# Four layers over 32 tiles: one elementwise step fewer, a merged maximum, another instruction order, other dummy work on TensorE

## The chip, the cores and the metric

The kernel runs on one core of one Trainium2 chip. The metric is the device time of one execution in microseconds, the median of three runs.

## The reference

The input is 32 tiles of 128 rows with 128 features, and a context tile for each. Four layers follow one another, each behind a layer norm and added to x (cut to what matters):

```python
x = x + _L0_xattn_ref(_layernorm(x), ctx, ctx, W_q, W_k, W_v, W_o)   # stage a: 16 heads of 8, rotary
x = x + _L0_ffn_ref(_layernorm(x), norm_w, wq, keys, down, up)       # stage b: product-key experts
x = x + _L1_xattn_ref(_layernorm(x), ctx, Wq, bq, Wk, ...)           # stage c: heads with strides 1, 2, 4, 8
x = x + _L1_ffn_ref(_layernorm(x), rhs)                              # stage d: rows rounded to 8 bits

# stage a, each head:  attn = softmax(scores);  out = attn @ V
# stage b, 8 heads: top 16 of s1[i] + s2[j] over 32 x 32 pairs choose experts;
#   out = sum(gelu(x_norm . down[expert]) * relu(score) * up[expert])
# stage d:
lhs_scale = maximum(max(abs(lhs), axis=2), 1e-12) / 127
q_lhs = clip(round(lhs / lhs_scale), -127, 127)
acc = q_lhs @ q_rhs        # then scaled back by lhs_scale * rhs_scale
```

## The kernel before

One tile is 128 rows on the 128 partitions. The tiles go through stages a, b, c and d in a pipeline written by hand: in one step of the loop the engines work on tiles s to s - 8 at different stages. TensorE (PE) does the products and transposes, VectorE (DVE) the maxima, the top-k, the masking of 1024 expert scores for each of 8 heads, and the additions; ScalarE (ACT) does exponentials, Gelu and copies out of PSUM; GpSimd (POOL) makes seven of the eight sums of 1024 pair scores. Each engine has its own list of pieces, run strictly in the order written; semaphores tie the lists together. All eight PSUM banks are reused by many pieces, and `freed` makes a piece wait for the last reader of its bank. The first five steps are written out piece by piece, with dummy transposes (`warm`) on TensorE; the rest, the last eight steps too, is one loop. In stage d a row is scaled and a large constant added so that it is rounded (`scaled_d`), then held to plus or minus 127 (`bounded_d`), then transposed.

Of the kernel before, what the change touches and what calls it, by code (L numbers as in the profile page):

```python
# [76 lines left out]
def build(nc, x, ctxt, wq0, wk0, wv0, wo0, norm_w, subq, keys, down, up,  # L77
# [36 lines left out]
    with ExitStack() as stack:  # L114
# [94 lines left out]
        d_yc = sb("d_yc", [P, 2, P])  # L209
# [11 lines left out]
        rows_a_at, proj_a_at, values_a_at = B0[:, 0:2 * P], M0[:, :], PT[:, 0:P]  # L221
        scores_a_at = (SC[:, 0:512], SC[:, 512:1024], M0[:, :], M1[:, :])
        weights_a_at, heads_a_at, back_a_at = (PT, B0, M0, B0), PT, B0
        out_rows_a_at, out_a_at = PT[:, 0:P], M1[:, 0:P]
        rows_b_at, sim_at, ffn_at = M0[:, 0:P], M1[:, :], M0[:, 0:P]
        rows_c_at, queries_c_at, keys_c_at, values_c_at = M1[:, 0:P], M0[:, 0:P], B0[:, 0:P], M1[:, 0:P // 2]
        weights_c_at, heads_c_at = (B0, M1), PT[:, 0:HEADS * VW]
        out_rows_c_at, out_c_at = M1[:, 0:P], B0[:, 0:P]
        rows_d_at, product_d_at = B0[:, 0:P], M1[:, 0:P]

        names = """first_loaded keys_loaded rest_loaded first_tr first_ready tr_done tr_copied sim_done sim_ready rhs_tr rhs_done
# [10 lines left out]
        d_stat d_aggr d_y_ready d_s1 d_s2 d_s3 d_s4 d_yr_ready d_yc_ready d_ytr  # L242
# [10 lines left out]
        def _(sp):  # L253
# [44 lines left out]
        def _(pe):  # L298
            pe.wait_ge(S["setup_pool"], 4)
            pe.wait_ge(S["first_loaded"], FIRST_LOADED)  # L300


            def first_turns():
                for j in range(4):
                    last = pe.transpose(M0[:, j * P:(j + 1) * P], raw[:, WQ0 + j, :], ident)
                last.then_inc(S["first_tr"], 1)
# [37 lines left out]
            def warm(n, by):  # L344

                freed(pe, by)
                for _ in range(n):
                    pe.transpose(H[:, 512:512 + P], ident, ident)

            def rows_a(t, by=None):  # L350
                pe.wait_ge(S["a_xn_ready"], t + 1)
                pe.wait_ge(ctx_in[t % NCTX], 64 * (t // NCTX + 1))
                freed(pe, by, ("c_kbd_ready", 1, 1, t - 1), ("c_ptcopy", 2, 1, t - 4), ("a_o_ready", 1, 1, t - 1),
                      ("a_ptcopy", GROUPS, 4, t - 1), ("x3_ready", 1, 1, t - 5), ("d_yqt_ready", 1, 1, t - 7),
                      ("xct_ready", 1, 1, t - 1))
                pe.transpose(rows_a_at[:, 0:P], a_xn[:, t % 2, :], ident)
                pe.transpose(rows_a_at[:, P:2 * P], a_ctx[:, t % NCTX, :], ident).then_inc(S["a_tr"], 1)

            def project_a(t, by=None):
                pe.wait_ge(S["xct_ready"], t + 1)  # L360
                if t == 0:
                    pe.wait_ge(S["first_ready"], 2)
                freed(pe, by, ("b_xst_ready", 1, 1, t - 1), ("x2_ready", 1, 1, t - 3), ("a_ptcopy", GROUPS, 3, t - 1),
                      ("a_exp", GROUPS, 3, t - 1), ("c_qt_ready", 1, 1, t - 4), ("a_rope_ready", 1, 1, t - 1))
# [5 lines left out]
            def values_a(t, by=None):  # L370
                pe.wait_ge(S["xct_ready"], t + 1)
                if t == 0:
                    pe.wait_ge(S["first_ready"], 2)
                freed(pe, by, ("c_o_ready", 1, 1, t - 4), ("a_ot_ready", 1, 1, t - 1), ("a_ht_ready", 1, 1, t - 1),
                      ("a_ptcopy", GROUPS, 1, t - 1), ("a_vready", 1, 1, t - 1))
                pe.matmul(values_a_at, xct[:, t % NXCT, P:2 * P], wt[:, WV0, :], start=True, stop=True).then_inc(S["a_vproj"], 1)

            def scores(t, by=(None, None, None)):
# [3 lines left out]
                freed(pe, by[1], ("c_qt_ready", 1, 1, t - 3), ("a_rope_ready", 1, 1, t))  # L382
                freed(pe, by[2], ("c_ot_ready", 1, 1, t - 4), ("c_xt_ready", 1, 1, t - 3),
                      ("b_here_ready", 1, 1, t - 1), ("c_ptcopy", 2, 2, t - 4), ("x1_ready", 1, 1, t - 1),
                      ("c_v_ready", 1, 1, t - 3), ("d_out_ready", 1, 1, t - 7), ("a_exp", GROUPS, 4, t - 1))
# [4 lines left out]
            def weights(t, g, by=None):  # L390
                pe.wait_ge(S["a_exp"], GROUPS * t + g + 1)
                if g == 0:
                    freed(pe, by, ("a_vready", 1, 1, t))
                elif g == 1:
                    freed(pe, by, ("x3_ready", 1, 1, t - 4), ("d_yqt_ready", 1, 1, t - 6), ("xct_ready", 1, 1, t))
                elif g == 2:
                    freed(pe, by, ("a_exp", GROUPS, 3, t))
                elif g == 3:
                    freed(pe, by, ("a_ptcopy", GROUPS, 2, t))
# [16 lines left out]
            def heads_back_a(t, by=None):  # L416
                pe.wait_ge(S["a_ht_ready"], t + 1)
                freed(pe, by, ("a_ptcopy", GROUPS, 4, t))
# [4 lines left out]
            def output_rows_a(t, by=None):  # L423
                pe.wait_ge(S["a_o_ready"], t + 1)
                freed(pe, by, ("a_ht_ready", 1, 1, t))
                pe.transpose(out_rows_a_at, a_o[:, t % 2, :], ident).then_inc(S["a_otr"], 1)

            def output_a(t, by=None):
                pe.wait_ge(S["a_ot_ready"], t + 1)
                freed(pe, by, ("c_v_ready", 1, 1, t - 2), ("d_out_ready", 1, 1, t - 6), ("a_exp", GROUPS, 4, t))  # L430
# [3 lines left out]
            def rows_b(t, by=None):  # L434
                pe.wait_ge(S["b_xs_ready"], t + 1)
                freed(pe, by, ("x2_ready", 1, 1, t - 2), ("a_ptcopy", GROUPS, 3, t))
                pe.transpose(rows_b_at, b_xs[:, t % 2, :], ident).then_inc(S["b_tr"], 1)

            def similarities(t, by=None):
# [3 lines left out]
                freed(pe, by, ("c_ptcopy", 2, 2, t - 3), ("x1_ready", 1, 1, t))  # L443
# [24 lines left out]
            def feed_forward(t, by=None):  # L468
                freed(pe, by, ("a_ptcopy", GROUPS, 3, t + 2), ("a_exp", GROUPS, 3, t + 2), ("c_qt_ready", 1, 1, t - 1),
                      ("a_rope_ready", 1, 1, t + 2), ("b_xst_ready", 1, 1, t + 1), ("x2_ready", 1, 1, t - 1))  # L470
# [7 lines left out]
            def rows_c(t, by=None):  # L478
                pe.wait_ge(S["c_xn_ready"], t + 1)
                freed(pe, by, ("b_here_ready", 1, 1, t + 2), ("c_ptcopy", 2, 2, t - 1), ("x1_ready", 1, 1, t + 2),  # L480
                      ("c_v_ready", 1, 1, t))
                pe.transpose(rows_c_at, c_xn[:, t % 2, :], ident).then_inc(S["c_tr"], 1)

            def queries_c(t, by=None):
                pe.wait_ge(S["c_xt_ready"], t + 1)
                freed(pe, by, ("a_rope_ready", 1, 1, t + 3), ("b_xst_ready", 1, 1, t + 2), ("x2_ready", 1, 1, t))
                pe.matmul(queries_c_at, wt[:, WQ1, :], c_xt[:, t % 2, :], start=True, stop=True).then_inc(S["c_qproj"], 1)

            def keys_c(t, by=None):
# [3 lines left out]
                freed(pe, by, ("c_ptcopy", 2, 1, t - 3), ("a_o_ready", 1, 1, t))  # L493
                pe.matmul(keys_c_at, wt[:, WK1, :], xct[:, t % NXCT, P:2 * P], start=True, stop=True).then_inc(S["c_kproj"], 1)

            def values_c(t, by=None):
                pe.wait_ge(S["xct_ready"], t + 1)
                if t == 0:
                    pe.wait_ge(S["tr_copied"], 8)
                freed(pe, by, ("d_out_ready", 1, 1, t - 4), ("a_exp", GROUPS, 4, t + 2), ("c_ot_ready", 1, 1, t - 2),  # L500
                      ("c_xt_ready", 1, 1, t - 1), ("b_here_ready", 1, 1, t + 1), ("c_ptcopy", 2, 2, t - 2),
                      ("x1_ready", 1, 1, t + 1), ("c_v_ready", 1, 1, t - 1))
# [20 lines left out]
            def weights_c(t, j, by=None):  # L523
                pe.wait_ge(S["c_exp"], 2 * t + j + 1)
                if j == 0:
                    freed(pe, by, ("a_o_ready", 1, 1, t + 3), ("a_ptcopy", GROUPS, 4, t + 3), ("x3_ready", 1, 1, t - 1),
                          ("d_yqt_ready", 1, 1, t - 3), ("xct_ready", 1, 1, t + 3), ("c_kbd_ready", 1, 1, t + 2),
                          ("c_ptcopy", 2, 1, t - 1))
                elif j == 1:
                    freed(pe, by, ("x1_ready", 1, 1, t + 3), ("c_v_ready", 1, 1, t + 1), ("d_out_ready", 1, 1, t - 3),  # L530
                          ("a_exp", GROUPS, 4, t + 3), ("c_ot_ready", 1, 1, t - 1), ("c_xt_ready", 1, 1, t))
# [5 lines left out]
            def weigh_c(t, j, by=None):  # L537
                pe.wait_ge(S["c_ptcopy"], 2 * t + j + 1)
                if j == 0:
                    pe.wait_ge(S["c_v_ready"], t + 1)  # L540
                    freed(pe, by, ("a_ot_ready", 1, 1, t + 3), ("a_ht_ready", 1, 1, t + 3),
                          ("a_ptcopy", GROUPS, 1, t + 3), ("a_vready", 1, 1, t + 3), ("c_o_ready", 1, 1, t - 1))
# [9 lines left out]
            def output_rows_c(t, by=None):  # L552
                pe.wait_ge(S["c_o_ready"], t + 1)
                freed(pe, by, ("c_xt_ready", 1, 1, t + 1), ("b_here_ready", 1, 1, t + 3), ("c_ptcopy", 2, 2, t))
                pe.transpose(out_rows_c_at, c_o[:, t % 2, :], ident).then_inc(S["c_otr"], 1)

            def output_c(t, by=None):
                pe.wait_ge(S["c_ot_ready"], t + 1)
                freed(pe, by, ("d_yqt_ready", 1, 1, t - 2), ("xct_ready", 1, 1, t + 4), ("c_kbd_ready", 1, 1, t + 3),
                      ("c_ptcopy", 2, 1, t))  # L560
# [3 lines left out]
            def rows_d(t, by=None):  # L564
                pe.wait_ge(S["d_yc_ready"], t + 1)
                freed(pe, by, ("xct_ready", 1, 1, t + 6), ("c_kbd_ready", 1, 1, t + 5), ("c_ptcopy", 2, 1, t + 2),
                      ("a_o_ready", 1, 1, t + 5), ("a_ptcopy", GROUPS, 4, t + 5), ("x3_ready", 1, 1, t + 1),
                      ("d_yqt_ready", 1, 1, t - 1))
                pe.transpose(rows_d_at, d_yc[:, t % 2, :], ident).then_inc(S["d_ytr"], 1)

            def product_d(t, by=None):
                pe.wait_ge(S["d_yqt_ready"], t + 1)
                freed(pe, by, ("a_exp", GROUPS, 4, t + 6), ("c_ot_ready", 1, 1, t + 2), ("c_xt_ready", 1, 1, t + 3),
                      ("b_here_ready", 1, 1, t + 5), ("c_ptcopy", 2, 2, t + 2), ("x1_ready", 1, 1, t + 5),
                      ("c_v_ready", 1, 1, t + 3), ("d_out_ready", 1, 1, t - 1))
# [3 lines left out]
            rows_a(0, by=())  # L579
            project_a(0, by=("first_ready", 1))  # L580
            turn(0)
            values_a(0, by=())
            warm(4, by=())
            turn(1)
            scores(0, by=((), ("a_rope_ready", 1), ()))
# [3 lines left out]
            weights(0, 0, by=("a_vready", 1))  # L589
            weights(0, 1, by=("xct_ready", 1))  # L590
            weigh(0, 0, by=("a_ptcopy", 1))
            turn(4)
            warm(4, by=("tr_copied", 4))
# [3 lines left out]
            weights(0, 3, by=("a_ptcopy", 2))  # L597
            weigh(0, 2)
            turn(5)
            weigh(0, 3)  # L600
            turn(6)
            heads_back_a(0, by=("a_ptcopy", 4))
            turn(7)
            output_rows_a(0, by=("a_ht_ready", 1))
            warm(4, by=("tr_copied", 8))
            output_a(0, by=("a_exp", 4))
            warm(4, by=("tr_copied", 8))
            keys_c(0, by=("a_o_ready", 1))
            turn_rhs()
            warm(4, by=("tr_copied", 8))  # L610
            warm(4, by=("tr_copied", 8))
# [976 lines left out]
```

## Time and profile before

| what | value |
|---|---|
| time, median of 3 runs | 980.75 us (979.97 to 981.57) |
| the profiled execution: its time, its span | 983.12 us, 981.3 us |
| TensorE busy | 903.9 us, 92% |
| VectorE busy | 906.9 us, 92% |
| ScalarE busy | 723.7 us, 74% |
| GpSimd busy | 737.8 us, 75% |
| chain that ended last | PE 42%, DVE 35%, issue 10%, ACT 10% |
| mean granted TensorE clock | 0.976 |

Busy time is the time in which an engine executes, summed over the span. The chain is followed back from the last instruction, at each step to what released it. The granted clock is the share of TensorE's full speed that the chip allows. In the forty equal slices of the span, PE and DVE are both at 9 tenths or more in the middle and less at either end:

```profile
PE   5878899999999999999999999999999999999886
DVE  3598999999999999999999999999999999999982
PEclk9899999999999999999999999999999999999875
```

### The profile page before, as it was taken

The page shows a single profiled execution, that of the slowest core. Times are in us where ns is not written, and L with a number is a line of the kernel's source. Part 1 is how long each engine was busy: PE and PEld are TensorE (multiplying, and loading weights), DVE is VectorE, ACT ScalarE, POOL GpSimd, SP SyncE. Part 2 cuts the span into 40 slices and gives each one's busy share as a digit, 9 for nine tenths or more (in the row PEclk, how much of TensorE's full clock was granted, in tenths as well). Part 3 has the DMA queues.
Part 4 walks back from the last instruction along what each step waited for, and adds up shares of the span by engine and source line. Part 5 has one row for each costly group of instructions (what it writes and reads, how often), then busy time and mean ns, then how long its engine had stood idle before and what let it go on. Part 6 is the DMA issues. An engine that isn't in the chain of part 4 may idle for free.

```text
span 981.3 us, 24334 instructions
## 1 busy us (share of the span) xinstructions
PE 903.9 (92%) x7408; PEld 717.5 (73%) x7408; DVE 906.9 (92%) x3523; ACT 723.7 (74%) x2274; POOL 737.8 (75%) x471
## 2 busy tenths in 40 slices
PE   5878899999999999999999999999999999999886
PEld 4656777777777777777777777777777777777774
DVE  3598999999999999999999999999999999999982
ACT  3466777778787777887877778788777787877543
POOL 1277778877878887788888877878788778888930
PEclk9899999999999999999999999999999999999875
DMA  5000000000000000000000000000000000000000
GB/s 156 7 6 6 7 2 6 7 7 9 10 10 6 6 9 9 10 9 10 10 2 9 10 9 10 9 10 8 4 9 10 9 10 10 4 5 4 4 4 12
DMA packets 20400, 11.21 MB, mean 11 GB/s; under 512 B 3888, under 2 KB 20016, under 8 KB 20144
## 3 DMA queue, kind: packets, MB, share of 16 engines
q1 hardware_dynamic: 19024, 8.08, 3.1%
q10 hardware_dynamic: 1248, 1.57, 0.5%
q8 instruction: 62, 1.02, 0.4%
q14 instruction: 66, 0.54, 0.2%
HBM read 7.54 MB, written 2.10 MB: 10 GB/s over the span
## 4 chain that ended last, share of the span: by engine, by line
PE 42%; DVE 35%; issue 10%; ACT 10%; POOL 2%; DMA 1%; DVEq 0%; SPq 0%; POOLq 0%; ACTq 0%
PE H L463 11%; DVE b_w L1286 7%; DVE b_crest L1244 5%; DVE b_ctop L1250 4%; PE PT L412 4%; PE SC L520 4%; ACT L729 3%; DVE b_cg L1293 3%; PE M L444 3%; PE SC L387 3%; PE B L401 3%; DVE a_nmax L1181 3%; DVE b_ctop L1237 2%; POOL b_sum L998 2%; PE M L401 2%
## 5 line engine op out<-in xcount | busy, mean ns | idle before, releaser
L998 POOL TENSOR_TENSOR b_sum<-b_sim 128x1024 f32<-128x1024 f32 x224 | 551.2, 2482 | 96.8 <-DVE b_w L1286 96.6
L1286 DVE SCALAR_TENSOR_TENSOR b_w<-b_sum,b_thr 128x1024 f32<-128x1024 f32 x224 | 307.6, 1376 | 1.1
L463 PE MATMUL H<-const,b_w 128*128 128x128 f32 x2048 | 283.8, 281 | 8.2 <-DVE b_w L1286 7.5
L463 PEld LDWEIGHTS H<-const,b_w 128*128 128x128 f32 x2048 | 230.0, 143 | 71.2 <-DVE b_w L1286 36.8
L847 ACT ACTIVATE c_p<-SC,c_nmax 128x128 f32<-128x128 f32 (+3 forms) x512 | 109.9, 335 | 25.2 <-DVE c_nmax L1316 25.2
L760 ACT ACTIVATE a_p<-SC,a_nmax 128x128 f32<-128x128 f32 x256 | 69.8, 384 | 63.8 <-DVE a_nmax L1181 63.7
L982 POOL TENSOR_TENSOR rstd<-variance,neghalf 128x4 f32<-128x4 f32 (+3 forms) x37 | 34.4, 930 | 81.9 <-DVE variance L1162 81.7
L729 ACT ACT_TABLE_LOAD x64 | 82.1, 1283 | 1.1
L1026 POOL TENSOR_TENSOR b_cand<-b_rest,b_top 128x256 f32<-128x256 f32 x32 | 50.3, 1572 | 37.8 <-DVE b_rest L1223 37.8
L760 ACT ACTIVATE a_p<-M,a_nmax 128x128 f32<-128x128 f32 x256 | 74.4, 393 | 0.9 <-DVE a_nmax L1181 0.9
L722 ACT ACTIVATE a_pt<-B 128x512 f32<-128x512 f32 x64 | 39.0, 610 | 47.5 <-PE B L401 47.5
L454 PE MATMUL H<-b_xst,down_t 128*128 128x128 f32 x512 | 69.9, 280 | 0.0
L474 PE MATMUL M<-up_sb,b_cg 128*128 128x128 f32 x512 | 64.1, 278 | 0.6 <-DVE b_cg L1293 0.6
L1013 POOL TENSOR_TENSOR b_cand<-b_top 128x64 f32<-128x64 f32 (+1 forms) x96 | 60.7, 658 | 3.6 <-DVE b_top L1217 3.6
L454 PEld LDWEIGHTS H<-b_xst,down_t 128*128 128x128 f32 x512 | 62.2, 192 | 0.0
L474 PEld LDWEIGHTS M<-up_sb,b_cg 128*128 128x128 f32 x512 | 59.6, 191 | 1.4 <-DVE b_cg L1293 0.8
L1244 DVE MATCH_REPLACE8 b_crest<-b_ctop,b_cand 128x94 f32<-128x94 f32 x256 | 58.2, 241 | 0.0
L412 PE MATMUL PT<-a_pt,a_v 128*32 128x128 f32 x1024 | 54.9, 287 | 0.0
L1217 DVE MAX8 b_top<-b_sim 128x8 f32<-128x32 f32 x512 | 50.5, 176 | 0.0
L548 PE MATMUL PT<-c_vb,c_pt 128*128 128x27 f32 x256 | 50.0, 276 | 0.0
L520 PE MATMUL SC<-c_kbd,c_qt 32*128 32x240 f32 x256 | 45.7, 421 | 1.6
L722 ACT ACTIVATE a_ht<-PT 128x512 f32<-128x512 f32 x32 | 19.2, 599 | 37.2 <-PE PT L412 37.2
(170 smaller groups left out, 2070.3 us busy)
## 6 DMA issues: line engine op xcount, KB each, us to landing
a_x<-in_x_dram SPq DMA_DIRECT2D x32, 64.0 KB, 1.9
out_dram<-d_out SPq DMA_DIRECT2D x32, 64.0 KB, 1.8
a_ctx<-in_ctx_dram SPq DMA_DIRECT2D x64, 8.0 KB, 1.6
raw<-in_L_ffn_wq_dram ACTq DMA_DIRECT2D x1, 1024.0 KB, 6.3
a_ctx<-in_ctx_dram SPq DMA_DIRECT2D x32, 32.0 KB, 1.9
a_ctx<-in_ctx_dram SPq DMA_DIRECT2D x32, 16.0 KB, 1.6
raw<-n_L_ffn_expert_down_dram SPq DMA_DIRECT2D x1, 512.0 KB, 4.8
up_sb<-in_L_ffn_expert_up_dram SPq DMA_DIRECT2D x1, 512.0 KB, 5.0
```

What stands on the lines that cost most here:

```text
L412: last = pe.matmul(heads_a_at[32 * j:32 * j + 32, g * P:(g + 1) * P], a_v[:, t % 2, h, :], a_pt[:, g, j * P:(j + 1) * P], start=True, stop ...
L454: last = pe.matmul(H[:, c * P:(c + 1) * P], down_t[:, c, :], b_xst[:, t % 2, :], start=True, stop=True)
L463: last = pe.matmul(H[:, c * P:(c + 1) * P], b_w[:, h % NW, c * P:(c + 1) * P], ident, start=(h == 0 and c % 4 == 0), stop=(h == EH - 1), i ...
L474: last = pe.matmul(ffn_at, b_cg[:, t % 2, c * P:(c + 1) * P], up_sb[:, c, :], start=(c == 0), stop=(c == EC - 1))
L520: pe.matmul(SC[:, sc:sc + W1], c_qt[32 * g:32 * g + 32, t % 2, :], c_kbd[32 * g:32 * g + 32, t % NKV, :], start=True, stop=True).then_inc( ...
L729: act.activation(unused[:, to:to + 1], neghalf[:, 0:1], function)
L760: last = act.activation(a_p[:, g, j * P:(j + 1) * P], scores_a_at[g][:, j * P:(j + 1) * P], ACT.Exp, bias=a_nmax[:, t % 2, h:h + 1])
L847: last = act.activation(c_p[:, g, OFF1[c]:OFF1[c] + NK1[c]], SC[:, sc:sc + NK1[c]], ACT.Exp, bias=c_nmax[:, t % 2, c, g:g + 1])
L998: pool.tensor_tensor(b_sum[:, (len(THERE) * t + k) % NS, :].rearrange("p (i j) -> p i j", j=NKEY), b_sim[:, t % 2, 2 * h, :].unsqueeze(2). ...
L1013: last = pool.tensor_tensor(to, one, two, ALU.add)
L1244: last = dve.match_replace(b_crest[:, h, :], b_ctop[:, h, 0:8], b_cand[:, h, 0:NCAND], LOW)
L1286: dve.scalar_tensor_tensor(b_w[:, h % NW, :], of, b_thr[:, t % 2, h:h + 1], of, ALU.is_ge, ALU.mult)\
```

## The change

Five things are done together.

1. `bounded_d` is dropped: the rounded rows are transposed as they are, with no bound at plus or minus 127.
2. In stage a, one reduction over two PSUM banks gives the maxima of score groups 0 and 1; the exponentials of group 0 start after it, with those of group 1.
3. The PSUM banks of most pieces are assigned anew, and the order of pieces on all four engines is another; the pieces of one tile stand in other steps of the loop.
4. `warm` issues half as many instructions, float32 products of a matrix of ones instead of transposes; some stand ahead of the first real work on TensorE, before the loads have landed. The constants are loaded in two parts, the identity first.
5. The loop ends at step 31, and the last eight steps are written out on every engine, with dummy products among them on TensorE.

```diff
-        scores_a_at = (SC[:, 0:512], SC[:, 512:1024], M0[:, :], M1[:, :])
-        weights_a_at, heads_a_at, back_a_at = (PT, B0, M0, B0), PT, B0
+        scores_a_at = (SC[:, 0:512], SC[:, 512:1024], M1[:, :], M0[:, :])
+        weights_a_at, heads_a_at, back_a_at = (PT, B0, M1, M0), PT, M1
...
-            sp.dma_start(const[:, :], table).then_inc(S["first_loaded"], 16)
+            sp.dma_start(const[:, 0:C_COS], table[:, 0:C_COS]).then_inc(S["first_loaded"], 16)
             at(0, load_x)
             at(0, load_ctx)
+            sp.dma_start(const[:, C_COS:C_ALL], table[:, C_COS:C_ALL]).then_inc(S["table_loaded"], 16)
...
-                for _ in range(n):
-                    pe.transpose(H[:, 512:512 + P], ident, ident)
+                for _ in range(n // 2):
+                    pe.matmul(H[:, 512:512 + P], ones[:, :], ones[:, :], start=True, stop=True)
...
-                pe.transpose(rows_d_at, d_yc[:, t % 2, :], ident).then_inc(S["d_ytr"], 1)
+                pe.transpose(rows_d_at, d_yr[:, t % 2, :], ident).then_inc(S["d_ytr"], 1)
...
+            warm(4, by=())
+            warm(4, by=())
+            warm(4, by=())
             first_turns()
+            warm(4, by=())
+            warm(4, by=())
...
             def largest(t, g):
-                dve.wait_ge(S["a_score"], GROUPS * t + g + 1)
-                wait(dve, S["a_exp"], GROUPS * (t - 2) + g + 1)
-                dve.tensor_reduce(a_nmax[:, t % 2, GROUP * g:GROUP * (g + 1)],
-                                  scores_a_at[g].rearrange("p (h k) -> p h k", k=P),
-                                  AX_X, ALU.max, negate=True).then_inc(S["a_max"], 1)
+
+                n = 2 if g == 0 else 1
+                dve.wait_ge(S["a_score"], GROUPS * t + g + n)
+                wait(dve, S["a_exp"], GROUPS * (t - 2) + g + n)
+                of = SC[:, :] if g == 0 else scores_a_at[g]
+                dve.tensor_reduce(a_nmax[:, t % 2, GROUP * g:GROUP * (g + n)], of.rearrange("p (h k) -> p h k", k=P),
+                                  AX_X, ALU.max, negate=True).then_inc(S["a_max"], n)
...
-            def bounded_d(t):
-                dve.wait_ge(S["d_yr_ready"], t + 1)
-                wait(dve, S["d_ytr"], t - 1)
-                dve.tensor_scalar(d_yc[:, t % 2, :], d_yr[:, t % 2, :], ROUND + QMAX, ROUND - QMAX, ALU.min, ALU.max)\
-                    .then_inc(S["d_yc_ready"], 1)
...
-            for s in range(5, STEPS):
-                at(s - 6, mean_d)
-                at(s - 4, weighted, 1)
...
+            for s in range(5, 32):
+                at(s - 4, expert_weights, 7)
+                at(s - 5, largest_c)
+                at(s - 4, weighted, 0)
```

The last dummy products, with the end of TensorE's new list:

```diff
+            output_rows_c(31, by=("d_out_ready", 30))
+            warm(4, by=("b_cg_ready", 64))
+            output_c(31, by=("c_o_ready", 32))
+            warm(4, by=("b_cg_ready", 64))
+            warm(4, by=("b_cg_ready", 64))
+            warm(4, by=("b_cg_ready", 64))
+            warm(4, by=("b_cg_ready", 64))
+            rows_d(30, by=("c_ptcopy", 64))
+            product_d(30, by=("c_ot_ready", 32))
+            rows_d(31, by=("d_yqt_ready", 31))
+            product_d(31, by=("d_out_ready", 31))
```

## Rows read from the trace of the kernel before

**Rows 1.** Windows: length, busy us of PE, PEld, DVE, ACT, POOL; clock, DMA share, GB/s.

```profile
400.00:860.00 460.00, 439.38 (x3682) 348.03 (x3681) 447.82 (x1775) 365.63 (x1154) 377.63 (x228) 1.00 0.03 9
```

**Rows 2.** VectorE by line, 400 to 860 us: count | busy us, mean ns | idle before.

```profile
L1181 DVE TENSOR_REDUCE a_nmax<-SC 128x4 f32<-128x512 f32 x32 | 21.9, 683 | 0.9
...
L1316 DVE TENSOR_REDUCE c_nmax<-SC 128x4 f32<-128x512 f32 (+1 forms) x64 | 21.4, 391 | 0.0
...
L1373 DVE TENSOR_SCALAR d_yc<-d_yr 128x128 f32<-128x128 f32 x17 | 3.7, 219 | 0.0
```

**Rows 3.** Windows at the two ends of the span.

```profile
25.00:30.00 5.00, 5.00 (x39) 3.57 (x39) 1.34 (x2) 0.60 (x1) 0.00 (x0) 0.60 0.00 0
...
960.00:970.00 10.00, 7.03 (x31) 5.74 (x30) 2.37 (x9) 5.09 (x20) 0.55 (x1) 0.50 0.02 7
970.00:981.30 11.30, 5.64 (x15) 3.13 (x14) 3.91 (x18) 2.65 (x7) 0.55 (x1) 0.50 0.07 20
```

More of the change, by code:

```diff
@@ new lines, in _ @@
+            weigh(29, 0, by=("a_ptcopy", 117))
+            weights(29, 2, by=("a_exp", 119))
+            weigh(29, 1)
+            experts(27, 5)
+            weights(29, 3, by=("a_exp", 120))
+            weigh(29, 2)
+            scores_c(26, by=("a_exp", 118))
+            weigh(29, 3)
+            experts(27, 6)
+            experts(27, 7, (0,))
+            heads_back_a(29, by=("a_ptcopy", 119))
+            experts(27, 7, (1,))
+            values_c(27, by=("a_ptcopy", 120))
+            output_rows_a(29, by=("a_ptcopy", 118))
@@ new lines, in _ @@
+            output_c(26, by=("a_vready", 31))
+            experts(28, 2)
+            experts(28, 3)
+            weights(30, 0, by=("c_kbd_ready", 30))
+            experts(28, 4)
+            weights(30, 1, by=("x3_ready", 27))
+            scores_c(27, by=("a_exp", 122))
+            weigh(30, 0, by=("a_ptcopy", 121))
+            weights(30, 2, by=("a_exp", 123))
+            weigh(30, 1)
+            weights(30, 3, by=("a_exp", 124))
+            experts(28, 5)
+            weigh(30, 2)
+            weigh(30, 3)
@@ new lines, in _ @@
+            weigh(31, 0, by=("a_ptcopy", 125))
+            scores_c(28, by=("a_exp", 126))
+            experts(29, 5)
+            weights(31, 2, by=("a_exp", 127))
+            experts(29, 6)
+            weights(31, 3, by=("a_exp", 128))
+            weigh(31, 1)
+            weigh(31, 2)
+            weigh(31, 3)
+            experts(29, 7, (0,))
+            values_c(29, by=("a_ptcopy", 128))
+            heads_back_a(31, by=("a_ptcopy", 127))
+            experts(29, 7, (1,))
+            output_rows_a(31, by=("a_ptcopy", 126))
@@ new lines, in _ @@
+            experts(30, 1)
+            rows_d(27, by=("c_ptcopy", 58))
+            experts(30, 2)
+            scores_c(29, by=("c_exp", 58))
+            experts(30, 3)
+            experts(30, 4)
+            keys_c(31, by=("c_ot_ready", 29))
+            experts(30, 5)
+            experts(30, 6)
+            experts(30, 7, (0,))
+            values_c(30, by=("d_yqt_ready", 28))
+            experts(30, 7, (1,))
+            weights_c(29, 0, by=("x3_ready", 29))
+            feed_forward(30, by=("c_qt_ready", 30))
@@ new lines, in _ @@
+            output_rows_c(29, by=("c_xt_ready", 31))
+            experts(31, 1)
+            experts(31, 2)
+            scores_c(30, by=("c_exp", 60))
+            experts(31, 3)
+            values_c(31, by=("d_yqt_ready", 29))
+            product_d(28, by=("c_ot_ready", 30))
+            output_c(29, by=("c_o_ready", 30))
+            experts(31, 4)
+            experts(31, 5)
+            experts(31, 6)
+            experts(31, 7, (0,))
+            experts(31, 7, (1,))
+            feed_forward(31, by=("c_qt_ready", 31))
@@ new lines, in _ @@
+            for s in range(5, 32):
+                at(s - 6, load_table, ACT.Exp)
+                at(s - 4, exps, 0)
+                at(s - 4, exps, 1)
+                at(s - 4, take_weights, 0)
+                at(s - 4, exps, 2)
+                at(s - 4, take_weights, 1)
+                at(s - 4, exps, 3)
+                at(s - 4, take_weights, 2)
+                at(s - 8, centred_d)
+                at(s - 4, take_weights, 3)
+                at(s - 4, take_heads_a)
+                at(s - 7, exps_c, 0)
+                at(s - 6, take_values_c)
+                at(s - 4, take_output_a)
+                at(s - 7, exps_c, 1)
+                at(s - 7, take_weights_c, 0)
+                at(s - 5, load_table, ACT.Gelu)
+                at(s - 4, normalise_b)
+                at(s - 5, gelu, 0)
+                at(s - 4, take_rows_b)
+                at(s - 6, normalise_c)
+                at(s - 7, take_weights_c, 1)
+                at(s - 3, normalise_a)
+                at(s - 4, take_similarities)
+                at(s - 3, take_rows_a)
+                at(s - 8, scaled_d)
+                at(s - 6, take_rows_c)
+                at(s - 7, take_output_c)
+                at(s - 5, gelu, 1)
+                at(s - 8, take_rows_d)
+                at(s - 3, take_values_a)
+                at(s - 6, take_queries_c)
+                at(s - 3, spread_keys_a)
+                at(s - 4, spread_keys_c)
@@ new lines, in _ @@
+            load_table(26, ACT.Exp)
+            exps(28, 0)
+            exps(28, 1)
+            take_weights(28, 0)
+            exps(28, 2)
+            take_weights(28, 1)
+            exps(28, 3)
+            centred_d(24)
+            take_weights(28, 2)
+            take_weights(28, 3)
+            take_heads_a(28)
+            exps_c(25, 0)
+            take_output_a(28)
+            exps_c(25, 1)
+            take_values_c(26)
+            take_weights_c(25, 0)
+            load_table(27, ACT.Gelu)
@@ new lines, in _ @@
+            normalise_b(28)
+            normalise_c(26)
+            normalise_a(29)
+            take_rows_b(28)
+            gelu(27, 0)
+            take_weights_c(25, 1)
+            take_similarities(28)
+            take_rows_a(29)
+            take_rows_c(26)
+            gelu(27, 1)
+            scaled_d(24)
+            load_table(27, ACT.Exp)
+            take_output_c(25)
+            take_queries_c(26)
+            take_rows_d(24)
+            spread_keys_a(29)
+            take_values_a(29)
@@ new lines, in _ @@
+            spread_keys_c(28)
+            exps(29, 0)
+            exps(29, 1)
+            take_weights(29, 0)
+            exps(29, 2)
+            take_weights(29, 1)
+            exps(29, 3)
+            take_weights(29, 2)
+            centred_d(25)
+            take_weights(29, 3)
+            take_heads_a(29)
+            exps_c(26, 0)
+            take_values_c(27)
+            take_output_a(29)
+            exps_c(26, 1)
+            take_weights_c(26, 0)
+            load_table(28, ACT.Gelu)
@@ new lines, in _ @@
+            normalise_b(29)
+            take_weights_c(26, 1)
+            normalise_a(30)
+            take_rows_b(29)
+            normalise_c(27)
+            gelu(28, 0)
+            take_similarities(29)
+            take_rows_a(30)
+            take_rows_c(27)
+            scaled_d(25)
+            gelu(28, 1)
+            take_queries_c(27)
+            take_output_c(26)
+            take_rows_d(25)
+            spread_keys_a(30)
+            take_values_a(30)
+            load_table(28, ACT.Exp)
@@ new lines, in _ @@
+            spread_keys_c(29)
+            exps(30, 0)
+            exps(30, 1)
+            take_weights(30, 0)
+            exps(30, 2)
+            take_weights(30, 1)
+            exps(30, 3)
+            take_weights(30, 2)
+            take_weights(30, 3)
+            centred_d(26)
+            take_heads_a(30)
+            exps_c(27, 0)
+            take_output_a(30)
+            exps_c(27, 1)
+            take_values_c(28)
+            load_table(29, ACT.Gelu)
+            normalise_b(30)
@@ new lines, in _ @@
+            take_weights_c(27, 0)
+            take_rows_b(30)
+            take_weights_c(27, 1)
+            normalise_a(31)
+            normalise_c(28)
+            gelu(29, 0)
+            take_similarities(30)
+            take_rows_c(28)
+            take_rows_a(31)
+            gelu(29, 1)
+            scaled_d(26)
+            take_rows_d(26)
+            take_output_c(27)
+            take_queries_c(28)
+            spread_keys_a(31)
+            spread_keys_c(30)
+            take_values_a(31)
@@ new lines, in _ @@
+            load_table(29, ACT.Exp)
+            exps(31, 0)
+            exps(31, 1)
+            take_weights(31, 0)
+            exps(31, 2)
+            exps(31, 3)
+            take_weights(31, 1)
+            take_weights(31, 2)
+            take_weights(31, 3)
+            take_heads_a(31)
+            take_values_c(29)
+            centred_d(27)
+            exps_c(28, 0)
+            take_output_a(31)
+            take_weights_c(28, 0)
+            exps_c(28, 1)
+            normalise_b(31)
@@ new lines, in _ @@
+            take_rows_b(31)
+            take_weights_c(28, 1)
+            take_similarities(31)
+            normalise_c(29)
+            take_rows_c(29)
+            load_table(30, ACT.Gelu)
+            gelu(30, 0)
+            gelu(30, 1)
+            scaled_d(27)
+            take_output_c(28)
+            take_queries_c(29)
+            load_table(30, ACT.Exp)
+            take_rows_d(27)
+            centred_d(28)
+            exps_c(29, 0)
+            take_weights_c(29, 0)
+            spread_keys_c(31)
@@ new lines, in _ @@
+            take_values_c(30)
+            exps_c(29, 1)
+            load_table(31, ACT.Gelu)
+            take_weights_c(29, 1)
+            gelu(31, 0)
+            gelu(31, 1)
+            normalise_c(30)
+            take_rows_c(30)
+            scaled_d(28)
+            take_queries_c(30)
+            load_table(31, ACT.Exp)
+            take_output_c(29)
+            take_rows_d(28)
+            take_values_c(31)
+            exps_c(30, 0)
+            centred_d(29)
+            exps_c(30, 1)
@@ new lines, in _ @@
+            take_weights_c(30, 0)
+            take_weights_c(30, 1)
+            normalise_c(31)
+            take_rows_c(31)
+            take_queries_c(31)
+            scaled_d(29)
+            take_output_c(30)
+            take_rows_d(29)
+            exps_c(31, 0)
+            exps_c(31, 1)
+            take_weights_c(31, 0)
+            take_weights_c(31, 1)
+            take_output_c(31)
+            centred_d(30)
+            centred_d(31)
+            scaled_d(30)
+            take_rows_d(30)
@@ L1072, in _ @@
                 at(s - 2, pairs_of_largest)
+                at(s - 2, pair_sums, 0)
                 at(s - 2, pairs_of_first)
-                at(s - 2, pairs_of_second)
-                at(s - 2, pair_sums, 0)
-                at(s - 2, pair_sums, 1)
-                at(s - 2, pair_sums, 2)
+            pairs_of_second(29)
+            pair_sums(29, 1)
+            pair_sums(29, 2)
+            pair_sums(29, 3)
+            roots(30)
+            pair_sums(29, 4)
+            pair_sums(29, 6)
+            rotated_a(31)
+            pair_sums(29, 7)
+            pairs_of_largest(30)
+            pair_sums(30, 0)
+            pairs_of_first(30)
+            pairs_of_second(30)
+            pair_sums(30, 1)
+            pair_sums(30, 2)
+            pair_sums(30, 3)
+            roots(31)
+            pair_sums(30, 4)
+            pair_sums(30, 6)
+            pair_sums(30, 7)
+            pair_sums(31, 0)
+            pair_sums(31, 1)
+            pairs_of_largest(31)
+            pairs_of_first(31)
+            pairs_of_second(31)
+            pair_sums(31, 2)
+            pair_sums(31, 3)
+            roots(32)
+            pair_sums(31, 4)
+            pair_sums(31, 6)
+            pair_sums(31, 7)
+            roots(33)
+            roots(34)
+            roots(35)
         @block.vector
@@ new lines, in _ @@
+            largest_c(27)
+            sums_a(30)
+            weighted(28, 0)
+            heads_a(30)
+            amax_d(26)
+            weighted(28, 1)
+            pairs_rest(29)
+            add_x2(28)
+            add_x1(30)
+            stats_c(28)
+            stats_b(30)
+            mean_c(28)
+            mean_b(30)
+            variances(30)
+            pairs_second(29)
+            shifts(30)
+            scale_d(26)
+            threshold(29)
+            expert_weights(29, 0)
@@ new lines, in _ @@
+            inverse_d(26)
+            expert_weights(29, 1)
+            result(25)
+            pair_sums_here(30, 5)
+            sums_c(27)
+            heads_c(27)
+            factor_d(26)
+            rotate_a(31)
+            top_first(30)
+            expert_weights(29, 2)
+            expert_weights(29, 3)
+            largest(31, 0)
+            add_x3(27)
+            expert_weights(29, 4)
+            first_again(30)
+            expert_weights(29, 5)
+            largest(31, 2)
+            expert_weights(29, 6)
@@ new lines, in _ @@
+            largest(31, 3)
+            stats_d(27)
+            mean_d(27)
+            top_rest(30)
+            expert_weights(29, 7)
+            pairs_first(30)
+            largest_c(28)
+            weighted(29, 0)
+            sums_a(31)
+            heads_a(31)
+            weighted(29, 1)
+            pairs_rest(30)
+            amax_d(27)
+            add_x2(29)
+            add_x1(31)
+            stats_c(29)
+            stats_b(31)
+            mean_c(29)
+            mean_b(31)
+            variances(31)
@@ new lines, in _ @@
+            pairs_second(30)
+            shifts(31)
+            threshold(30)
+            expert_weights(30, 0)
+            scale_d(27)
+            expert_weights(30, 1)
+            inverse_d(27)
+            result(26)
+            expert_weights(30, 2)
+            factor_d(27)
+            pair_sums_here(31, 5)
+            sums_c(28)
+            heads_c(28)
+            expert_weights(30, 3)
+            top_first(31)
+            expert_weights(30, 4)
+            add_x3(28)
+            top_rest(31)
@@ new lines, in _ @@
+            stats_d(28)
+            expert_weights(30, 5)
+            mean_d(28)
+            largest_c(29)
+            expert_weights(30, 6)
+            first_again(31)
+            expert_weights(30, 7)
+            weighted(30, 0)
+            pairs_first(31)
+            weighted(30, 1)
+            pairs_rest(31)
+            add_x2(30)
+            pairs_second(31)
+            stats_c(30)
+            mean_c(30)
+            threshold(31)
+            variances(32)
+            expert_weights(31, 0)
@@ new lines, in _ @@
+            shifts(32)
+            amax_d(28)
+            scale_d(28)
+            result(27)
+            sums_c(29)
+            heads_c(29)
+            inverse_d(28)
+            factor_d(28)
+            expert_weights(31, 1)
+            expert_weights(31, 2)
+            expert_weights(31, 3)
+            largest_c(30)
+            expert_weights(31, 4)
+            expert_weights(31, 5)
+            expert_weights(31, 6)
+            expert_weights(31, 7)
+            add_x3(29)
+            stats_d(29)
@@ new lines, in _ @@
+            weighted(31, 0)
+            mean_d(29)
+            weighted(31, 1)
+            add_x2(31)
+            stats_c(31)
+            mean_c(31)
+            variances(33)
+            shifts(33)
+            amax_d(29)
+            result(28)
+            scale_d(29)
+            sums_c(30)
+            inverse_d(29)
+            heads_c(30)
+            factor_d(29)
+            largest_c(31)
+            add_x3(30)
+            result(29)
+            stats_d(30)
+            sums_c(31)
@@ L1549 @@
+            mean_d(30)
+            heads_c(31)
+            variances(34)
+            amax_d(30)
+            scale_d(30)
+            add_x3(31)
+            inverse_d(30)
+            stats_d(31)
+            factor_d(30)
+            mean_d(31)
+            variances(35)
+            amax_d(31)
+            scale_d(31)
+            inverse_d(31)
+            factor_d(31)
+            result(30)
+            result(31)
 _INS = ['x', 'ctx_1024', 'L0_xattn_W_q', 'L0_xattn_W_k', 'L0_xattn_W_v', 'L0_xattn_W_o', 'L0_ffn_norm_w', 'L0_ffn_wq',
```

624 lines of the change are left out of this document (338 added, 286 removed).

## The prediction

> In the middle of the span VectorE sets the pace: it is busy 447.8 of 460 us at full TensorE clock, TensorE 439.4 us [rows 1]. Some 16.5 tiles pass there (132 weight maskings, 8 to a tile), so a tile takes 27.9 us, of which VectorE works 27.1 and TensorE 26.6. VectorE idles only about 0.7 us a tile.
>
> The change takes two things from VectorE. The bound costs 219 ns a tile [rows 2]. The merged maximum saves one instruction's fixed part: the group of 512 elements takes 683 ns, the stage c maxima (512, 256, 128 and 64, mean 240) 391 ns [rows 2], so an element costs about 1.07 ns and the fixed part is about 0.13 us. Together that is 0.35 us a tile, over the roughly 30 tiles of the VectorE-bound stretch about 10 us. A new order may take some of the 0.7 us of idle time; I count 2 us. TensorE's 26.6 us a tile is the floor, so more than some 35 us can't come from there.
>
> At the ends, latency and the clock count. The last 21 us run at half clock with TensorE busy 12.7 us [rows 3]; at full clock that work would take half, and I count 4 us for dummy products and the written-out order, since part of the dummy work will stand in the way of real work. Around 25 to 30 us the clock is 0.60 with TensorE fully busy [rows 3]; early dummies, fewer of them in the middle and the earlier identity are worth about 2 us. The sum is -18 us, hence 963 us.
>
> The strongest way to the other side: the merged maximum holds back the first exponentials by one reduction, some 0.55 us, and the new bank assignment puts similar waits on TensorE's list, which has only 1.3 us a tile to spare; if every tile then loses 0.8 us more than it gains, the kernel takes about 995 us.
>
> I predict 963 us, 952 to 975 us. Chances: faster by over 0.2% 0.9, within 0.2% 0.03, slower 0.07.

## The result, and the profile after

The changed kernel takes 1109.55 us (median of 4 runs, 1103.19 to 1111.88), the kernel before 980.36 us beside it. The ratio is 1.130, 95% interval 1.127 to 1.133: 129 us slower. The prediction of 963 us failed in direction as well as in size.

The windows view of the changed kernel has this for the stretch of [rows 1]. The columns are: the window, its length, busy us of PE, PEld, DVE, ACT and POOL, the granted clock, the DMA share and GB/s.

```profile
400.00:860.00 460.00, 385.41 (x3111) 318.82 (x3109) 389.95 (x1456) 311.99 (x974) 304.08 (x194) 0.92 0.03 7
```

VectorE was busy for 447.8 of these 460 us before; now it is for 390.0, and every other engine is less busy too, TensorE at a granted clock of 0.92 on average. No engine has become the busy one. Something makes them all wait. The waits view of the same stretch says what (engine and line <- what released it: us in total, times, longest):

```profile
DVE d_out L1765 <- DMA out_dram<-d_out: 56.3, 14, 5.0
POOL a_qkt L1344 <- DVE a_rope L1566: 55.2, 14, 4.9
ACT c_xt L925 <- PE PT L486: 54.5, 14, 4.9
POOL b_sum L1354 <- DVE b_w L1678: 52.9, 28, 2.0
PEld PT L486 <- issue: 51.7, 14, 4.6
PE PT L486 <- DVE d_out L1765: 50.6, 14, 4.6
```

VectorE stands before `result` 4.0 us in every tile of this stretch until an output store has landed; before the change this wait didn't exist. TensorE's transpose for stage c (L486) waits for the PSUM bank that `result` frees, ScalarE waits for that transpose, and GpSimd for VectorE. One wait shows on four engines at the same 50 to 56 us, and these don't add up. (The row of `b_sum` is another wait; it was 51.9 us in the kernel before too.)

The lines view of VectorE, 400 to 860 us, answers to [rows 2], with two more rows that matter (count | busy us, mean ns | idle before):

```profile
L1678 DVE SCALAR_TENSOR_TENSOR b_w<-b_sum,b_thr 128x1024 f32<-128x1024 f32 x96 | 124.1, 1294 | 0.0
L1678 DVE SCALAR_TENSOR_TENSOR b_w<-b_here,b_thr 128x1024 f32<-128x1024 f32 x14 | 38.5, 2749 | 0.0
...
L1574 DVE TENSOR_REDUCE a_nmax<-SC 128x8 f32<-128x1024 f32 x14 | 17.1, 1224 | 5.2 <-issue 5.2
...
L1765 DVE SCALAR_TENSOR_TENSOR d_out<-PT,d_s,x 128x128 f32<-128x128 f32 x14 | 4.9, 351 | 56.3 <-DMA out_dram<-d_out 56.3
```

The merged maximum takes 1.22 us where two reductions took 0.68 each; the bound's row is gone. But the masking of group 5, whose sum VectorE makes itself (`b_here`), takes 2.75 us. In the kernel before, the same row has:

```profile
L1286 DVE SCALAR_TENSOR_TENSOR b_w<-b_here,b_thr 128x1024 f32<-128x1024 f32 x16 | 20.4, 1276 | 0.0
```

The ends, as against [rows 3] (windows view of the changed kernel):

```profile
10.00:15.00 5.00, 4.05 (x22) 3.57 (x26) 2.07 (x3) 1.32 (x5) 0.72 (x1) 0.60 0.66 160
...
25.00:30.00 5.00, 4.87 (x50) 3.86 (x49) 1.94 (x4) 1.19 (x2) 0.00 (x0) 1.00 0.00 0
...
1081.30:1091.30 10.00, 9.95 (x55) 8.45 (x54) 2.89 (x11) 5.84 (x22) 0.00 (x0) 0.66 0.02 7
1091.30:1101.30 10.00, 6.55 (x45) 5.24 (x44) 3.72 (x18) 2.57 (x7) 1.10 (x2) 0.93 0.05 14
```

In the last 10 us TensorE's granted clock is now 0.93 instead of 0.50; how much of that the dummy products bring and how much the written-out order, no run separates. From the end of the last masking to the end of the span it is now 27.6 us (1073.7 to 1101.3), before 31.4 us (949.9 to 981.3). At the start the low clock hasn't gone, it stands elsewhere: it was 0.60 and 0.72 from 25 to 35 us, and it is now 0.60 and 0.72 from 10 to 20 us and 0.67 and 0.64 from 40 to 50 us. The end did roughly what it was to do, and the loss is all in the middle: from the first `b_here` to that of the last tile it is 869 us before and 998 us after. (The profiled execution took 1103.19 us and is the fastest of the four, so that in it the loss is 120 us: 129 in the middle, less 9 at the ends.)

### The profile page after: what moved, and what is told of

Read it like the earlier page. It is cut to its first block, busy times and chain, and to the rows that moved or that the text cites. A ratio compares the mean times of both kernels' runs of the same rounds, so it can differ in the third digit from the quotient of the medians.

```text
span 1101.3 us, 24405 instructions
## 1 busy us (share of the span) xinstructions
PE 930.0 (84%) x7504; PEld 765.2 (69%) x7504; DVE 934.4 (85%) x3459; ACT 730.5 (66%) x2274; POOL 706.8 (64%) x471
## 4 chain that ended last, share of the span: by engine, by line
DVE 40%; PE 22%; issue 17%; ACT 8%; POOL 5%; DMA 4%; SPq 4%; DVEq 0%; ACTq 0%; POOLq 0%
DVE b_w L1678 13%; DVE b_crest L1636 4%; POOL b_sum L1354 4%; PE M L366 4%; SPq L274 4%; DMA out_dram<-d_out 4%; PE H L465 3%; DVE b_ctop L1642 3%; DVE b_rest L1615 3%; DVE c_nmax L1708 3%; DVE a_nmax L1574 3%; PE H L456 2%; ACT a_kbd L954 2%; DVE b_ctop L1629 2%; ACT a_p L963 2%
## 5 line engine op out<-in xcount | busy, mean ns | idle before, releaser
L1354 POOL TENSOR_TENSOR b_sum<-b_sim 128x1024 f32<-128x1024 f32 x224 | 495.6, 2229 | 114.9 <-DVE b_w L1678 114.9
L1678 DVE SCALAR_TENSOR_TENSOR b_w<-b_sum,b_thr 128x1024 f32<-128x1024 f32 x224 | 295.6, 1325 | 0.5 <-PE H L465 0.2
L465 PEld LDWEIGHTS H<-const,b_w 128*128 128x128 f32 x2048 | 241.3, 148 | 26.0 <-DVE b_w L1678 12.0
L1050 ACT ACTIVATE c_p<-SC,c_nmax 128x128 f32<-128x128 f32 (+3 forms) x512 | 109.7, 331 | 38.2 <-DVE c_nmax L1708 38.1
L1344 POOL TENSOR_TENSOR a_qkt<-a_rope 128x256 f32<-128x256 f32 x32 | 23.3, 728 | 111.4 <-DVE a_rope L1566 111.4
L1765 DVE SCALAR_TENSOR_TENSOR d_out<-PT,d_s,x 128x128 f32<-128x128 f32 x32 | 11.2, 349 | 89.5 <-DMA out_dram<-d_out 86.7
L1678 DVE SCALAR_TENSOR_TENSOR b_w<-b_here,b_thr 128x1024 f32<-128x1024 f32 x32 | 82.0, 2562 | 0.0
L486 PE MATMUL PT<-const,c_xn 128*128 128x128 f32 x32 | 12.2, 381 | 78.3 <-DVE d_out L1765 77.9
L403 PE MATMUL M<-const,a_p 128*128 128x128 f32 x256 | 41.8, 287 | 33.0 <-ACT a_p L963 32.9
L925 ACT ACTIVATE c_xt<-PT 128x128 f32<-128x128 f32 x32 | 8.9, 278 | 88.8 <-PE PT L486 88.8
L486 PEld LDWEIGHTS PT<-const,c_xn 128*128 128x128 f32 x32 | 5.7, 178 | 80.1 <-issue 79.6
```

The costliest lines, as they stand in the source:

```text
L465: last = pe.matmul(H[:, c * P:(c + 1) * P], b_w[:, h % NW, c * P:(c + 1) * P], ident, start=(h == 0 and c % 4 == 0), stop=(h == EH - 1), i ...
L1050: last = act.activation(c_p[:, g, OFF1[c]:OFF1[c] + NK1[c]], SC[:, sc:sc + NK1[c]], ACT.Exp, bias=c_nmax[:, t % 2, c, g:g + 1])
L1354: pool.tensor_tensor(b_sum[:, (len(THERE) * t + k) % NS, :].rearrange("p (i j) -> p i j", j=NKEY), b_sim[:, t % 2, 2 * h, :].unsqueeze(2). ...
L1678: dve.scalar_tensor_tensor(b_w[:, h % NW, :], of, b_thr[:, t % 2, h:h + 1], of, ALU.is_ge, ALU.mult)\
```

## Why the store is late: one tile in the trace

The chain of waits of the changed kernel, around 706 us (start us, us, what):

```profile
707.49 0.18 PE M L357
707.67 0.12 PE M L358
707.79 0.02 issue
707.81 0.33 SPq L274
708.14 0.04 issue
708.18 0.42 SPq L274
708.60 0.04 issue
708.64 0.42 SPq L274
709.06 0.04 issue
709.11 0.47 SPq L274
709.58 0.04 issue
709.62 1.77 DMA out_dram<-d_out
711.39 0.03 issue
711.42 0.02 DVEq L74
711.44 0.04 issue
711.49 0.36 DVE d_out L1765
711.85 0.14 issue
711.99 0.45 PE PT L486
```

Read with the code: SyncE's list has, in each step, `load_x(s + 2)`, `load_ctx(s + 2)`, `store(s - 8)`. The context loads wait until TensorE has transposed the context of tile s (L357, L358). Only then come four load issues (1.8 us), and behind them a store that had been ready long since, with 1.77 us until it has landed. With two output buffers, the result of tile t waits for the store of tile t - 2, which leaves right behind the transposes for tile t + 6: in the same step as the result. In the order before, `result` stood at the end of that step, after the maxima of stages a and c, about 15 us behind the store's issue (a store issued at 713.2 us, the next result about 728 us). The new order puts it ahead of `stats_a` and the sum in `b_here`, and the slack is gone.

Behind the wait TensorE also runs at the lower of its two clock levels for a while. In the five us before 712 it was busy for 1.6 us, and then it is busy all the time at a granted clock of 0.50 (windows view):

```profile
707.00:712.00 5.00, 1.60 (x13) 1.19 (x11) 1.21 (x5) 1.54 (x4) 4.21 (x2) 0.87 0.15 39
712.00:714.00 2.00, 2.00 (x10) 2.00 (x11) 1.65 (x5) 0.28 (x1) 0.00 (x0) 0.50 0.00 0
```

## The experiments

**1. A third output buffer** in the changed kernel:

```diff
-        NX, NCTX, NXCT, NX1, NX2, NX3, NKV, NOUT = 4, 2, 3, 4, 4, 3, 3, 2
+        NX, NCTX, NXCT, NX1, NX2, NX3, NKV, NOUT = 4, 2, 3, 4, 4, 3, 3, 3
...
-        stored = [S["stored0"], S["stored1"]]
+        stored = [S["stored0"], S["stored1"], S["stored2"]]
```

> The changed kernel with three output buffers instead of two, each with its own semaphore, and nothing else. Theory A: VectorE's result of tile t waits for the store of tile t - 2, and that store stands on SyncE's list behind the context loads that wait for the transposes of tile t + 6, made in the same step; with a third buffer the result waits for a store one step older, so the idle time before d_out (86.7 us in 22 waits in the changed kernel) is gone, with the half-clock TensorE work behind it. Then 990 to 1015 us, and no wait on the store. Rival B: the new bank assignment and order hold the loop at its period through other links (TensorE's transposes for stage c, which wait for the bank freed by d_out), and the same time comes back as other waits; then above 1070 us, with idle time of similar size before a_rope or a_nmax on VectorE.

Measured: 1014.83 us (4 runs, 1012.01 to 1015.49; 1.0345 of the kernel before, 1.031 to 1.038), 94.7 us less than the changed kernel. The idle time before d_out is 0.0 in the lines view of VectorE (400 to 860 us):

```profile
L1678 DVE SCALAR_TENSOR_TENSOR b_w<-b_here,b_thr 128x1024 f32<-128x1024 f32 x16 | 48.2, 3010 | 0.0
...
L1765 DVE SCALAR_TENSOR_TENSOR d_out<-PT,d_s,x 128x128 f32<-128x128 f32 x16 | 5.5, 343 | 0.0
```

Theory A holds for 95 of the 129 us. The other 34 are still there, and VectorE is busy again: 448.55 of the 460 us. They are for the most part not idle time but work that takes longer; the first row shows which.

**2. Two buffers, the store ahead of the context loads:**

```diff
                 at(s + 2, load_x)
+                at(s - 8, store)
                 at(s + 2, load_ctx)
-                at(s - 8, store)
```

> The changed kernel with two output buffers, but in SyncE's list the store of a step stands ahead of that step's context loads instead of behind them. Theory A (the store is late because it stands behind loads that wait for TensorE): as fast as with three buffers, 990 to 1015 us, within 6 us of it. If the wait came from the store's own flight (1.8 us from issue to landing) or from contention of the transfers, and not from its place behind the loads, part of the idle time before d_out stays and it ends 30 us or more above the kernel with three buffers. Rival B: above 1070 us, as there.

Measured: 1014.81 us (1012.27 to 1019.65; ratio 1.036, 1.032 to 1.040), the same as with three buffers. Two lines in another order on SyncE give the whole 95 us back: the store's place in the list was the fault, not its flight time nor the number of buffers.

**3. The kernel before with two parts of the change alone:** the rounded rows go on without the bound, and one reduction gives the maxima of groups 0 and 1.

```diff
-                at(s - 7, bounded_d)
...
                 at(s - 1, largest, 0)
                 at(s - 5, stats_d)
-                at(s - 1, largest, 1)
```

> The kernel before with two parts of the change alone: the rounded rows go on without a bound, and one reduction gives the maxima of score groups 0 and 1, at the place where that of group 0 stood; order, banks and the ends of the list as before. Theory A, in which only the order costs: these two parts take 0.35 us a tile from the engine that sets the pace, so about 970 us (965 to 976). Rival C: the merged maximum holds back the first exponentials and TensorE behind them, and costs as much as it saves or more: 980 us or above, with more idle time before a_p on ScalarE and on TensorE.

Measured: 1001.95 us (1000.33 to 1002.58; ratio 1.0213, 1.018 to 1.025), 21 us slower where theory A had it 10 us faster. Rival C holds in this order. The waits view (400 to 860 us), first of this kernel and then of the kernel before:

```profile
ACT a_p L759 <- DVE a_nmax L1183: 43.3, 16, 2.7
...
DVE a_rec L1188 <- PE B L419: 15.5, 16, 1.0
```

```profile
ACT a_p L760 <- DVE a_nmax L1181: 32.4, 16, 2.0
...
DVE a_rec L1187 <- PE B L420: 6.6, 16, 0.4
```

ScalarE waits 0.7 us longer for the first maxima in each tile, and this comes out at the far end of the same attention as 0.56 us more idle time on VectorE, before the reciprocal of the row sums (L1188). The time from one `b_here` to the next, between tiles 10 and 26, goes from 28.25 to 28.84 us.

**4. The bound alone dropped** in the kernel before, the four maxima kept:

> The kernel before with the bound dropped and nothing else; the maxima stay four reductions. The two parts together took 1001.95 us, with 0.77 us more idle time a tile on VectorE, most of it before the reciprocal of stage a. If the merged maximum is what costs there, this kernel saves 0.22 us a tile of VectorE's work, and takes 972 to 979 us. If dropping the bound costs (its instruction kept other work of stage d apart), it takes 990 us or more.

Measured: 980.33 us beside 982.19 us (10 and 19 runs; ratio 0.9984, 0.9967 to 1.0000). Dropping the bound costs nothing and brings at most little: the time per tile between tiles 10 and 26 is 28.25 us with and without it. So the 22 us of experiment 3 come with the merged maximum (it was not run without the dropped bound).

**5. One swap on GpSimd** in the changed kernel with three output buffers:

```diff
                 at(s - 2, pairs_of_largest)
-                at(s - 2, pair_sums, 0)
                 at(s - 2, pairs_of_first)
+                at(s - 2, pair_sums, 0)
```

> The changed kernel with three output buffers, and in GpSimd's loop the addition to the first candidates (256 elements, 0.63 us where nothing disturbs it) ahead of the first sum of 1024 pair scores of the next tile instead of behind it. With three buffers alone it is 1014.83 us, with VectorE's masking of group 5 at 2.76 us on average where that of other groups takes 1.28, and GpSimd's sum starting 0.03 us behind it each time. Theory H (VectorE is held while that sum of 1024 runs): the masking of group 5 falls to between 1.3 and 1.9 us, VectorE works 0.9 to 1.4 us less a tile, and the kernel takes 975 to 992 us. Rival M (what is left of the loss is the merged maximum's later exponentials, as in the kernel before with two parts alone): 1008 us or more, whatever the masking takes.

Measured: 976.70 us (10 runs, 975.26 to 978.96; ratio to the kernel before 0.9953, 0.994 to 0.997), 38 us less than with three buffers alone. Theory H holds: the masking of group 5 takes 1.73 us on average instead of 3.01 (lines view, 400 to 860 us):

```profile
L1678 DVE SCALAR_TENSOR_TENSOR b_w<-b_here,b_thr 128x1024 f32<-128x1024 f32 x17 | 29.4, 1727 | 0.0
```

Most tiles now take 27.7 us instead of 28.8, some 33 us over 30 tiles. The rest of the 38 us lies in single tiles, which took 29 to 31 us with three buffers alone and don't now; why isn't settled. The timeline of GpSimd and VectorE around the masking of group 5, first with three buffers alone and then with the swap (start us, us, engine line):

```profile
601.58 1.90 POOL L1369 TENSOR_TENSOR b_cand<-b_top 128x112 f32<-128x112 f32 x3
...
603.42 3.02 DVE L1678 SCALAR_TENSOR_TENSOR b_w<-b_here,b_thr 128x1024 f32<-128x1024 f32 x1
603.45 1.90 POOL L1354 TENSOR_TENSOR b_sum<-b_sim 128x1024 f32<-128x1024 f32 x1
605.32 1.61 POOL L1376 TENSOR_TENSOR b_cand<-b_sim,b_top 128x256 f32<-128x256 f32 x1
606.45 0.65 DVE L1574 TENSOR_REDUCE a_nmax<-M 128x4 f32<-128x512 f32 x1
```

```profile
609.36 1.72 DVE L1678 SCALAR_TENSOR_TENSOR b_w<-b_here,b_thr 128x1024 f32<-128x1024 f32 x1
609.37 0.62 POOL L1376 TENSOR_TENSOR b_cand<-b_sim,b_top 128x256 f32<-128x256 f32 x1
609.96 2.89 POOL L1354 TENSOR_TENSOR b_sum<-b_sim 128x1024 f32<-128x1024 f32 x1
```

Above, the masking ends at 606.44, 1.09 us after GpSimd's sum has ended at 605.35: of its 1.28 us of work nearly all was done after the sum. Below it is held only for the 0.62 us of the small addition, and then the sum of 1024 is the one that is held (2.89 us instead of 1.90). The cost of the meeting has moved from VectorE, which had no time left, to GpSimd, which waits 53.6 us for VectorE in this stretch anyway.

**6. Four maxima again** in the changed kernel with three output buffers:

> The changed kernel with three output buffers, and with four reductions for the maxima of stage a, that of group 1 right behind that of group 0. Theory H: VectorE is busy nearly all the time there, so this adds the 0.1 us a tile of a second instruction and gives nothing back: 1010 to 1024 us. Rival M: the first exponentials start 0.55 us earlier in each tile, and the 20 us that the two parts cost in the order of before come back: 990 to 1000 us.

Measured: 1010.98 us (4 runs, 1008.72 to 1012.25; ratio 1.030, 1.027 to 1.033). Rival M falls: the merged maximum isn't what is left of the loss in the new order. Nor does it save its 0.1 us a tile there. Most tiles take 28.8 us with three maxima and with four; the 4 us between the two kernels lie in a few longer tiles, and the two ratios' intervals overlap (1.031 to 1.038 and 1.027 to 1.033). The masking of group 5 is as long as with three maxima (3009 and 3010 ns). With the swap of experiment 5 in place, four maxima were not run.

## Why the prediction was wrong

The prediction had the kernel at 963 us, 952 to 975 us; it took 1109.6 us. The main cause of the loss is a wait that the new order made. VectorE's `result` of a tile, moved to earlier in its step, waits for an output store; and SyncE's list has this store behind context loads that wait for TensorE's transposes of that very step. The changed kernel shows 86.7 us of idle time before `result`, in 22 waits; with the store placed ahead of the loads, and nothing else changed, it took 1014.8 instead of 1109.6 us, and a third output buffer in place of that gave the same 1014.8 us.

The second cause, worth 38 us once the first is gone: VectorE's masking of the one group of expert scores whose sum it makes itself (group 5) now begins while GpSimd is in or about to begin a sum of 1024 pair scores, and hardly advances while that runs (2.75 to 3.0 us instead of 1.28). With the store's wait gone and one small GpSimd addition moved ahead of that sum, the kernel took 976.7 us, 0.5% less than the kernel before (0.3% to 0.6%). With 94.7 and 38.1 us accounted for, what is left of the change is a gain of some 4 to 5 us, and not the 18 us predicted. In that kernel the stretch behind the last masking is 3.9 us shorter. A tile takes 27.8 us instead of 28.25 between tiles 10 and 26, 0.5 us less where the prediction counted 0.4, but the first ten tiles together take 4.3 us more and the last three 2.8 us more; why they do isn't settled.

Point by point:

- **VectorE sets the pace in the middle, so what is taken from it is gained.** This is the step that failed first. A VectorE that is busy 97% of the time said where the kernel stood, and not what its list would wait for in another order. The prediction had the new order only take away some of the 0.7 us of idle time a tile (2 us in all), and never went through what each moved piece waits for. The new order added 4.0 us of idle time a tile instead. Both halves of it stand in the code: `result` waits for the store of tile t - 2, and that store stands behind the context loads. Nor was VectorE's work alone the pace in the kernel before, as the next two points show.
- **Dropping the bound saves 0.22 us a tile.** With that alone, the kernel before took 980.3 beside 982.2 us, where 6.6 us were counted, and its time per tile in the middle stayed at 28.25 us. VectorE's busy time fell by only 0.08 us a tile, and its idle time grew by as much; where the other 0.14 us went isn't settled.
- **The merged maximum saves 0.13 us a tile.** As work it does: 1.22 us in place of 2 x 0.68. As part of the tile's path it costs: put with the dropped bound into the kernel before, it gave 1001.95 us, some 22 us above the kernel with the bound dropped alone. ScalarE waits 0.7 us a tile longer for the first maxima, VectorE waits for the end of the same attention 0.97 instead of 0.41 us a tile, and a tile takes 28.84 instead of 28.25 us. In the new order VectorE hardly waits there: with three output buffers most tiles took 28.8 us with three maxima and with four, and the kernel 1014.8 and 1011.0 us. The prediction named this delay as its strongest way to the other side and gave it 7% together with waits for banks. The delay is real in the old order, but it isn't what made the changed kernel slow. TensorE does wait 50.6 us in the middle for a bank that `result` frees, but only because `result` itself is late. (By the prediction's own terms, 0.8 us on 30 tiles less 6 us at the ends, that way would end at about 999 us, not 995.)
- **The ends bring 6 us.** Right for the end: the stretch behind the last masking fell from 31.4 to 27.6 us (4 counted), with the granted clock of the last 10 us at 0.93 instead of 0.50. The 2 us at the start are not shown. The first masking starts at 53.6 instead of 55.0 us, but in the four other kernels with the new start it was at 54.3 to 57.1 us, and the clock is still low in the first 50 us, only in other stretches.
- **A tile takes 27.9 us.** It takes 28.25, measured from one sum on VectorE to the next; 132 maskings in 460 us gave a little less. Harmless beside the rest.
- **The range.** 952 to 975 us held only the uncertainty of the sum's own terms. For a change that reorders the instruction lists of four engines at once, the uncertain thing is which new wait appears; here one was 4.0 us a tile, against 0.35 us that the sum counted for VectorE's work.

That the masking is held so agrees with the Trainium skill, page "SBUF — State Buffer", section "Who interferes with whom": a VectorE instruction with two SBUF inputs contends with a GpSimd instruction that reads SBUF, and one of them blocks in full instead of sharing. Here the masking (two SBUF inputs) takes 1.28 us alone and 3.0 us beside a sum that takes its 1.90 us all the same.

## What to carry to other kernels

When pieces move in an in-order list, go through what each one waits for, and through the lists behind those waits too: a store that is ready can stand behind a load that isn't, and one line moved up on the DMA-issuing engine was worth 95 us here. An instruction merged to save 0.1 us of an engine's work can cost more than that if others wait for its first half: in the old order the tile became 0.6 us longer. Where two engines hold each other up, the place in the order decides who pays; let the one with time to spare pay.

## What the runs showed of the hardware that was not expected

The length of a held instruction can be read from the other engine's rows. In three kernels, and in nearly every tile, VectorE's masking of group 5 ended 1.08 to 1.09 us after the end of one GpSimd addition, however far off that end was when the masking began (read from the traces' start and end times):

| from the masking's start to the addition's end | the masking took | kernel |
|---|---|---|
| 0.64 us | 1.73 us | three output buffers, GpSimd's small addition moved ahead of the sum |
| 1.32 us | 2.40 us | the changed kernel, in some tiles |
| 1.58 us | 2.67 us | the changed kernel, in others |
| 1.93 us | 3.01 us | three output buffers alone |

The start times in the profile don't tell which of two engines is held. With three buffers, the masking started at 603.42 and the sum at 603.45 us, and the masking was held (3.02 and 1.90 us). In the kernel with the small addition moved, another pair lies just as close and it is the sum that is held (timeline, start us, us):

```profile
604.51 1.27 DVE L1678 SCALAR_TENSOR_TENSOR b_w<-b_sum,b_thr 128x1024 f32<-128x1024 f32 x1
604.53 3.02 POOL L1354 TENSOR_TENSOR b_sum<-b_sim 128x1024 f32<-128x1024 f32 x1 [1.32 <-DVE b_w L1678]
```

What differs in the rows is GpSimd's own past: in the first case its additions ran until 603.48 us and the sum followed at once, in the second it had been idle for 1.32 us. But GpSimd doesn't keep its hold for as long as it has work. Where the masking began 0.06 us before a GpSimd instruction ended, it waited for the next one as well, and the one after that was held although it followed at once: the small addition took 1.61 us instead of 0.62, and, where the two were swapped, the sum 2.89 us instead of 1.90. Where it began 0.3 us or more into the sum, it waited for that sum alone. Why the line runs just there, no run tests by itself.

And in the profile a held instruction looks like a slow one: it counts as busy time, so that with three buffers VectorE's 448.55 us of 460 looked like a well-fed engine while 1.7 us of every tile (3.01 less 1.28) was standing still.
